# A message-passing layer in one kernel: source columns copied for every other pair only, and no second tiles

## The chip, the cores and the metric

The kernel runs on one core of one Trainium2 chip. The metric is the time of one execution on the device, in microseconds (us).

## The reference, cut to what matters

A graph has N = 12500 nodes with 64 features and E = 212500 edges with 32 features; the edges are sorted by their destination node. All is fp32. Each edge makes a message from its source row, its destination row and its own features; messages are summed by destination; each node is updated, added to its input and normalised:

```
msg_in   = concat(nodes[row], nodes[col], edge_features)      # 64 + 64 + 32
messages = relu(msg_in @ mW1 + mb1) @ mW2 + mb2               # hidden 128, out 64
agg      = segment_sum(messages, col, N)
upd      = relu(concat(nodes, agg) @ uW1 + ub1) @ uW2 + ub2
out      = layernorm(nodes + upd)
```

The kernel multiplies by mW2 after the sum, so that what is summed by destination is the hidden row of 128.

## The kernel before, in words

**A table of sources.** First, x @ mW1[0:64] is computed for all nodes and stored in device memory as `table_src` (12500 rows of 128). An edge's source share is then one row of 512 bytes.

**Tiles and pairs.** Edges go in tiles of 128; eight tiles are a *pair* p (1024 edges), and there are 208 pairs, 0 to 207. Pair 207 is short: four tiles and one of 20 edges. Four buffers (slots k = p mod 4) hold what belongs to a pair. Pairs 0 to 5 ("raw") take their source rows from x directly, and the loop with the table begins at pair 6.

**What each engine does for a pair p.** The loop is written out by hand as `step(it, k)` with p = 4 it + k, once per engine; each engine works through its own list in that order and waits on semaphores.
- GpSimd (`step` by L756): one indirect DMA per tile, each gathering 128 rows of `table_src` into `gath`; for pair p it first waits until the add of pair p - 4 has freed the slot (`hsum_made`).
- SP: loads the destination window, the edge features and the destinations of later pairs, and the row transfers of `load_rows` (L653 to L662).
- VectorE: the one-hot matrices (L1220, L1228), `add_gathered` (L1254), which adds `gath` to what TensorE made in `ps_pre` and writes `hid`, and the adding of a pair's sums to `agg` (L1279, L1280).
- ScalarE: ReLU on `hid` (L1061) and the copy of a destination window into `rhs` (L1023).
- TensorE: `pre` (L871) makes destination and edge shares of a pair in `ps_pre`, `summing` (L897, L899) sums `hid` by destination.

In step p VectorE adds pair p - 1, ScalarE applies ReLU to p - 1, TensorE sums p - 2 and makes `pre` of p + 1. From step 24 on, each four steps also carry a chunk of 256 nodes through the update (L942 to L953, L1110 to L1122, L1344, L1348); three chunks are left for the end.

**Column tiles.** GpSimd gathers not all eight tiles. From pair 11 on (`has_cols`, L452), the last tile's 128 sources are taken in another way. x lies transposed in SBUF (`xdeg`, a node is a column of 64), and the columns of the tile's sources are copied one by one into `col_x`, which TensorE multiplies by mW1[0:64] (L884) on top of `pre`. The 128 are shared: 12 by SP as rows of `table_src`, moved straight into the first 12 rows of the gather buffer, whose other rows are zero; 60 column copies by ScalarE; 56 by VectorE, 28 of them two steps ahead of the pair and 28 one step ahead. Copies are L512, in `copy_batch`; the column numbers come into registers from a table that VectorE and TensorE make in steps 6 to 8 (`col_f`, L1302; `col_tab`, L1307).

**Second tiles.** In every 16th pair (28, 44, ... 204: `is_two`, L422) the seventh tile is made of columns as well. Its 128 copies are spread over the 16 steps before, 8 a step, by ScalarE in even and by VectorE in odd steps (`copy_two`, L449), and VectorE's add of such a pair is in three parts (L1250 to L1254).

So the number of gathers that GpSimd issues for a pair is that of one line:

```
return rows_of(p) if is_last(p) else PT - has_cols(p) - is_two(p)
```

Of the kernel before, what the change touches and what calls it, by code (L numbers as in the profile page):

```python
# [26 lines left out]
ALU = mybir.AluOpType  # L27
# [3 lines left out]
P = 128  # L31
# [10 lines left out]
SLOTS = 4  # L42
# [42 lines left out]

EARLY = 16
COL_FROM = 11
COL_TILE = PT - 1
COL_ROWS = 12
COL_ACT = 60  # L90
# [3 lines left out]
DVE_FROM = COL_ROWS + COL_ACT  # L94
WORD = 4
COL_MADE = 6
TWO_EVERY = 16
TWO_AT = 12
TWO_FIRST = 28
TWO_TILE = COL_TILE - 1  # L100
TWO_PART = 8
TWO_PAIRS = list(range(TWO_FIRST, LAST_PAIR, TWO_EVERY))
TAB = -(-(PAIRS + 1 + len(TWO_PAIRS)) // 2)
LAST_ROWS = TILES - 1
LAST_TILES = ((LAST_ROWS, P), (TILES, TAIL))

GR = H + 1
SUM_ROWS = -(-(N + P) // P) * P

assert TWO_FIRST - TWO_EVERY - 1 >= COL_FROM - 2 and TWO_FIRST % TWO_EVERY == TWO_AT and TWO_AT % 2 == 0 and TWO_EVERY * TWO_PART == P  # L110
assert RAW + SLOTS < COL_FROM <= EARLY and COL_MADE + 4 < COL_FROM < SLOTS * LAG
assert SLOTS < RAW < 2 * SLOTS and sorted(ZEROS_ACT + ZEROS_DVE) == list(range(-(-(XN + 1) // XL)))
assert PAIRS == SLOTS * ITERS == SI * SR + 1 and 0 < TAIL < P and LAST <= NP == P and len(STAGES) == SLOTS
assert N == 2 * (CHUNKS * NP + LAST) and N == 4 * (XN * 2 * P + XLAST) and ENDS == 3
# [2 lines left out]
def gnn_kernel(nc, x, xT, srcT, dst, dstT, edgeT, mW1, mb1, mW2T, mb2, uW1, ub1, uW2, ub2, out):  # L117
# [4 lines left out]
    with ExitStack() as ctx:  # L122
        def sb(name, shape, dt=F32):
            return ctx.enter_context(nc.sbuf_tensor(name, shape, dt))
# [27 lines left out]
        col_f = sb("col_f", [P, 2 * TAB])  # L152
        col_tab = sb("col_tab", [P, 2, P], I32)
        col_x = sb("col_x", [D, SLOTS, P])
        two_x = sb("two_x", [D, 2, P])
        root = sb("root", [P, 1])

        ident = sb("ident", [P, P])
# [99 lines left out]
        pe_steps = sem("pe_steps")  # L258
        rhs_made = sem("rhs_made")
        cols_listed = sem("cols_listed")  # L260
        two_act = sem("two_act")
        two_dve = sem("two_dve")
        cols_turned = sem("cols_turned")
        cols_tabled = sem("cols_tabled")
        cols_act = sem("cols_act")
# [153 lines left out]

            return hid[:, r, j * D:(j + 1) * D] if r < SLOTS else raw_x[:, r - SLOTS, j, :]  # L420

        def is_two(p):  # L422

            return p in TWO_PAIRS

        def two_for(p):


            at = p + 2 + (TWO_AT - p - 2) % TWO_EVERY
            return at if is_two(at) else None  # L430

        def two_start(p):

            return (TWO_EVERY - 1 - (two_for(p) - 2 - p)) // 2 * TWO_PART

        def two_parts(p):


            return (TWO_PAIRS.index(p) + 1) * (TWO_EVERY // 2)

        def copy_two(eng, copy, p, first, done):

            at, start = two_for(p), first + two_start(p)
            regs = load_regs(eng, PAIRS + 1 + TWO_PAIRS.index(at), start, TWO_PART)
            of = [column(eng, reg, start + j >= COL_ROWS) for j, reg in enumerate(regs)]
            for col in of:
                eng.lower_ap(col)
            for j, col in enumerate(of):
                ins = copy(two_x[:, at // TWO_EVERY % 2, start + j:start + j + 1], col)  # L449
            ins.then_inc(done, 1)  # L450

        def has_cols(p):  # L452

            return COL_FROM <= p < PAIRS

        def col_tile(p):

# [1 line left out]

        def gathers_of(p):  # L460

            return rows_of(p) if is_last(p) else PT - has_cols(p) - is_two(p)

        def got(p):

# [12 lines left out]

        def has_rows(p):

            return COL_FROM <= p < LAST_PAIR

        def rows_got(p):

# [95 lines left out]
        def _(sp):  # L580
# [71 lines left out]
            def load_rows(p, k):  # L652

                if p == COL_FROM:
                    sp.wait_ge(cols_tabled, 4)
                sp.wait_ge(hsum_made, p - SLOTS + 1)
                if not has_rows(p - SLOTS):
                    sp.wait_ge(gath_zero, p - COL_FROM + 1)
                let(sp)
                for n, reg in enumerate(load_regs(sp, p, 0, COL_ROWS)):  # L660
                    src = sp.snap(reg, donate=True, min_val=0, max_val=N - 1)
                    sp.dma_start(gath[n:n + 1, k, COL_TILE * H:PW], table_src[bass.ds(src, 1), :]).then_inc(rows_in[k], 16)  # L662

# [131 lines left out]
        def _(pe):  # L795
# [57 lines left out]
            def pre(p, it, k):  # L853

                to = ps_pre[k % 2]
                pe.wait_ge(lhs_made, p + 1)
                pe.wait_ge(edge_in[k], it * 16 + 16)
                pe.wait_ge(rhs_made, p + 1)
                if is_raw(p):
                    pe.wait_ge(raw_copied, p + 1)  # L860
                    pe.wait_ge(raw_zero, 1)
                    for j in range(PT):
                        nc.tensor.matmul(to[:, j * H:(j + 1) * H], lhs[:, k, j * P:(j + 1) * P], rhs[:, k, :], start=True, stop=False)
                        mm = nc.tensor.matmul(to[:, j * H:(j + 1) * H], raw_t[:, j * P:(j + 1) * P], w_src[:, :], start=False, stop=True)
                    mm.then_inc(raw_pre, 1)
                    return
                pe.wait_ge(hsum_made, p - 1)
                for j, m in tiles_of(p):
                    by_cols = has_cols(p) and (j == col_tile(p) or j == TILES and is_last(p))
                    two = is_two(p) and j == TWO_TILE  # L870
                    mm = nc.tensor.matmul(to[0:m, j * H:(j + 1) * H], lhs[:, k, j * P:j * P + m], rhs[:, k, :], start=True,  # L871
                                          stop=not by_cols and not two)
                    if two:
                        pe.wait_ge(two_act, two_parts(p))
                        pe.wait_ge(two_dve, two_parts(p))
                        nc.tensor.matmul(to[0:m, j * H:(j + 1) * H], two_x[:, p // TWO_EVERY % 2, :], w_src[0:D, :], start=False, stop=True)
                    if by_cols:
                        if p == COL_FROM:
                            pe.wait_ge(col_zero, 1)
                        if j == col_tile(p):  # L880
                            pe.wait_ge(cols_act, col_batches(p) + is_last(p))
                            pe.wait_ge(cols_dve, 2 * col_batches(p))
                        of = col_x[:, k if j == col_tile(p) else PAIRS % SLOTS, 0:m]
                        mm = nc.tensor.matmul(to[0:m, j * H:(j + 1) * H], of, w_src[0:D, :], start=False, stop=True)  # L884
                return mm
# [16 lines left out]
            def step(it, k):  # L902
# [1 line left out]

                before = pair(it, k, 1)
                if it * SLOTS + k == COL_MADE + 1:
                    pe.wait_ge(cols_listed, 4)
                    for half in range(2):
                        ins = nc.tensor.transpose(ps_node[0:TAB, half * P:(half + 1) * P], col_f[:, half * TAB:(half + 1) * TAB], ident[:, :])
                    ins.then_inc(cols_turned, 1)  # L910
# [83 lines left out]
        def _(act):  # L994
# [75 lines left out]
            def step(it, k):  # L1070
# [9 lines left out]
                if has_cols(p + 2):  # L1080
# [4 lines left out]
                    for start in range(COL_ROWS + 2 * COL_LOAD, DVE_FROM, COL_LOAD):  # L1085
                        done = copy_batch(act, nc.scalar.copy, to, start, load_regs(act, p + 2, start, COL_LOAD))
                    done.then_inc(cols_act, 1)
                if p >= TWO_FIRST - TWO_EVERY - 1 and p % 2 == 0 and two_for(p):
                    copy_two(act, nc.scalar.copy, p, 0, two_act)
                if p + 2 >= COL_FROM and has_cols(p + 3):  # L1090
                    first_regs(p + 3)
                if p + 2 == LAST_PAIR:
# [52 lines left out]
        def _(dve):  # L1145
# [93 lines left out]
            def add_gathered(p, it, k):  # L1239
# [5 lines left out]
                    dve.wait_ge(rows_in[k], rows_got(p))  # L1245
                if is_last(p):
                    dve.wait_ge(last_made, len(LAST_TILES))
                if is_two(p):
                    at = slice(TWO_TILE * H, COL_TILE * H)
                    nc.vector.tensor_copy(hid[:, k, at], ps_pre[k % 2][:, at])  # L1250
                    at = slice(COL_TILE * H, PW)
                    nc.vector.tensor_tensor(hid[:, k, at], ps_pre[k % 2][:, at], gath[:, k, at], ALU.add)
                at = slice(0, (TWO_TILE if is_two(p) else rows_of(p)) * H)
                nc.vector.tensor_tensor(hid[:, k, at], ps_pre[k % 2][:, at], gath[:, k, at], ALU.add).then_inc(hsum_made, 1)  # L1254
                if COL_FROM <= p + SLOTS < COL_FROM + SLOTS:
                    dve.wait_ge(hsum_made, p + 1)
                    nc.vector.memset(gath[:, k, COL_TILE * H:PW], 0.0).then_inc(gath_zero, 1)

# [24 lines left out]
            def step(it, k):  # L1283
# [10 lines left out]
                at = place_sums(p - 3) if p >= 3 else None  # L1294
                if p == COL_MADE:
                    dve.wait_ge(idx_last_in, 16)
                    twos = slice(PAIRS + 1, PAIRS + 1 + len(TWO_PAIRS))
                    two_i = slice(TWO_FIRST * PT + TWO_TILE, LAST_PAIR * PT, TWO_EVERY * PT)
                    for at_f, at_i in ((twos, two_i), (slice(0, LAST_PAIR), slice(COL_TILE, LAST_PAIR * PT, PT)),
                                       (slice(LAST_PAIR, PAIRS + 1), slice(LAST_PAIR * PT + LAST_ROWS, LAST_PAIR * PT + LAST_ROWS + 2)),  # L1300
                                       (slice(2 * TAB - 1, 2 * TAB), slice(0, 1))):
                        nc.vector.tensor_copy(col_f[:, at_f], idx_all[:, at_i]).then_inc(cols_listed, 1)  # L1302
                if p == COL_MADE + 2:
                    dve.wait_ge(cols_turned, 1)
# [17 lines left out]
                if has_cols(p + 2):  # L1322
                    to = (k + 2) % SLOTS
                    held = load_regs(dve, p + 2, DVE_FROM, COL_DVE)
                    copy_batch(dve, nc.vector.tensor_copy, to, DVE_FROM, held).then_inc(cols_dve, 1)
                if p >= TWO_FIRST - TWO_EVERY - 1 and p % 2 == 1 and two_for(p):
                    copy_two(dve, nc.vector.tensor_copy, p, P // 2, two_dve)

            def tail(i):
                if i == 0:  # L1330
# [110 lines left out]
```

## Time and profile before

| | |
|---|---|
| median of three runs | 1902.92 us (1895.33 to 1903.43) |
| profiled execution | 1903.28 us |
| its span, first to last instruction | 1901.6 us |
| busy: TensorE, VectorE, ScalarE, GpSimd | 76%, 83%, 81%, 72% of the span |
| mean granted TensorE clock | 0.80 of 2.4 GHz |
| gathers of L756 | 1403, from 64.4 to 1850.1 us |

The profile calls TensorE PE (PEld its weight loads), VectorE DVE, ScalarE ACT, GpSimd POOL and SyncE SP. "Busy" leaves out register, branch, semaphore and DMA-issuing instructions. "Idle before" is the time in which an engine had no instruction before the one shown, and the arrow names what ended it; "issue" means that it waited for nothing that the profile shows. The chain of waits is followed back from the last instruction to whatever released each step.

### The profile page before, as it was taken

Reading aid. Unit: us, or ns where it says so; the run is one execution under the profiler, and the core shown is the slowest. Engines: PE = TensorE matmul, PEld = TensorE weight load, DVE = VectorE, ACT = ScalarE, POOL = GpSimd, SP = SyncE. Lnnn points to the kernel's source line nnn. Section 1 sums busy time; section 2 is a strip of 40 time slices with the busy share of each in tenths; the row PEclk is TensorE's granted clock in tenths of the full one; section 3 lists DMA queues with packets and bytes.
Section 4 is the critical chain, followed back from the end, with each engine's and each line's share of the span. In section 5 each row is a group of like instructions: output and inputs, shape, how many; then the busy total and the mean of one; then the engine's idle time right before and its main releaser. Section 6 shows DMA issues by size and latency. Waiting matters only on the chain.

```text
span 1901.6 us, 63311 instructions
## 1 busy us (share of the span) xinstructions
PE 1438.7 (76%) x8842; PEld 1339.0 (70%) x8842; DVE 1581.7 (83%) x13232; ACT 1543.4 (81%) x13345; POOL 1371.7 (72%) x1465
## 2 busy tenths in 40 slices
PE   6786777877877777777777787777777777777888
PEld 6676766766766776766776676666776767777777
DVE  5568888888888888888888888888888888888884
ACT  4258888888888888888888888888888888888884
POOL 7767777777777777777777777777777777777760
PEclk9898777778778878778877877888877878877775
DMA  9754444444444444444444444444444444444430
GB/s 229 195 128 123 116 124 116 117 125 116 115 118 122 115 123 117 121 118 115 126 116 120 118 114 119 119 113 113 125 113 113 118 118 114 126 116 117 123 107 7
DMA packets 123452, 228.54 MB, mean 120 GB/s; under 512 B 50895, under 2 KB 72426, under 8 KB 122576
## 3 DMA queue, kind: packets, MB, share of 16 engines
q1 hardware_dynamic: 68342, 125.25, 23.0%
q0 software_dynamic: 46432, 93.61, 20.2%
q10 hardware_dynamic: 8254, 5.59, 1.2%
q14 instruction: 348, 2.84, 0.5%
q8 instruction: 76, 1.25, 0.3%
HBM read 214.65 MB, written 9.60 MB: 118 GB/s over the span
## 4 chain that ended last, share of the span: by engine, by line
ACT 50%; DVE 14%; issue 11%; PE 9%; ACTq 8%; DVEq 4%; DMA 1%; SPq 1%
ACT col_x L512 41%; DVE col_x L512 8%; ACTq L494 7%; DVEq L494 4%; PE ps_sum L897 3%; ACT hid L1061 3%; ACT two_x L449 3%; PE ps_pre L871 2%; DVE lhs L1228 2%; DVE hid L1254 2%; ACT rhs L1023 1%; DMA table_src<-gath 1%; ACTq L510 1%; ACT sq L1115 1%; DVE xdeg L1280 1%
## 5 line engine op out<-in xcount | busy, mean ns | idle before, releaser
L756 POOL DMA_INDIRECT gath<-table_src,idx_all x1403 | 1323.9, 944 | 463.1 <-issue 418.8
L512 ACT COPY col_x<-xdeg 64x1 f32 x11840 | 1136.9, 187 | 117.2 <-issue 116.6
L897 PE MATMUL ps_sum<-onehot,hid 128*128 128x96 f32 x3322 | 584.5, 349 | 419.6 <-ACT rhs L1023 412.7
L897 PEld LDWEIGHTS ps_sum<-onehot,hid 128*128 128x128 f32 x3322 | 549.2, 258 | 459.0 <-issue 456.3
L512 DVE COPY col_x<-xdeg 64x1 f32 x11044 | 711.8, 135 | 141.7 <-issue 131.8
L871 PE MATMUL ps_pre<-rhs,lhs 128*128 128x128 f32 x3226 | 509.9, 324 | 10.7 <-DVE lhs L1228 8.1
L871 PEld LDWEIGHTS ps_pre<-rhs,lhs 128*128 128x128 f32 x3226 | 489.8, 239 | 14.3 <-DVE lhs L1228 9.4
L1228 DVE TENSOR_SCALAR_CACHE_REDUCE lhs<-lhs,place 96x1024 f32<-96x1024 int32 x208 | 262.8, 1264 | 57.1 <-PE ps_sum L804 37.8
L1254 DVE TENSOR_TENSOR hid<-ps_pre,gath 128x1024 f32<-128x1024 f32 x202 | 242.8, 1202 | 11.3 <-ACTq L1056 5.8
L1061 ACT ACTIVATE hid<-hid 128x1024 f32<-128x1024 f32 x202 | 211.8, 1049 | 11.8 <-DVE hid L1254 4.6
L1220 DVE TENSOR_TENSOR onehot<-ps_iota,dst_rel 128x768 f32<-128x768 f32 (+1 forms) x209 | 196.5, 941 | 0.1
L1023 ACT COPY rhs<-ps_sum 96x128 f32<-96x128 f32 x208 | 54.1, 261 | 127.2 <-issue 87.4
L899 PE MATMUL ps_sum<-ident,deg 96*128 96x96 f32 x416 | 107.0, 350 | 0.0
L449 DVE COPY two_x<-xdeg 64x1 f32 x768 | 55.0, 136 | 59.4 <-issue 59.3
L804 PE MATMUL ps_sum<-w_dst,xwin 65*96 65x128 f32 x416 | 94.9, 311 | 12.1 <-DMA xwin<-in_xT_dram 12.1
L884 PE MATMUL ps_pre<-w_src,col_x 64*128 64x128 f32 x396 | 97.5, 326 | 0.0
L899 PEld LDWEIGHTS ps_sum<-ident,deg 96*128 96x128 f32 x416 | 89.2, 265 | 0.2 <-issue 0.2
L449 ACT COPY two_x<-xdeg 64x1 f32 x768 | 80.2, 187 | 0.7 <-issue 0.4
L884 PEld LDWEIGHTS ps_pre<-w_src,col_x 64*128 64x128 f32 x396 | 59.3, 188 | 25.6 <-issue 2.9
L804 PEld LDWEIGHTS ps_sum<-w_dst,xwin 65*96 65x96 f32 x416 | 51.4, 162 | 36.0 <-DMA xwin<-in_xT_dram 12.5
L1279 DVE TENSOR_TENSOR agg<-agg,ps_sum 128x96 f32 x208 | 50.7, 244 | 12.8 <-PE ps_sum L899 7.3
L1280 DVE TENSOR_TENSOR xdeg<-xdeg,ps_sum 1x96 f32 x208 | 52.6, 253 | 6.4
(120 smaller groups left out, 631.3 us busy)
## 6 DMA issues: line engine op xcount, KB each, us to landing
lhs<-in_dst_dram SPq DMA_DIRECT2D x207, 384.0 KB
gath<-table_src SPq DMA_DIRECT2D x2352, 0.5 KB
lhs<-in_edgeT_dram SPq DMA_DIRECT2D x207, 128.0 KB
gath<-table_src,idx_all POOLq DMA_INDIRECT x1403
table_src<-gath SPq DMA_DIRECT2D x12, 512.0 KB, 8.2
xwin<-in_xT_dram SPq DMA_DIRECT2D x208, 24.0 KB
out_dram<-yout ACTq DMA_DIRECT2D x48, 64.0 KB, 2.1
xdeg<-in_xT_dram ACTq DMA_DIRECT2D x4, 512.0 KB, 11.0
```

What stands on the lines that cost most here:

```text
L449: ins = copy(two_x[:, at // TWO_EVERY % 2, start + j:start + j + 1], col)
L494: eng.load(regs[n:n + 32], col_tab[row:row + 1, half, start + n:start + min(n + 32, count)])
L512: ins = copy(col_x[:, k, start + n + j:start + n + j + 1], col)
L756: pool.indirect_dma_start(gath[0:m, k, j * H:(j + 1) * H], None, table_src, src_by_tile(p, j, m)).then_inc(gathered[k], 16)
L871: mm = nc.tensor.matmul(to[0:m, j * H:(j + 1) * H], lhs[:, k, j * P:j * P + m], rhs[:, k, :], start=True, stop=not by_cols and not two)
L884: mm = nc.tensor.matmul(to[0:m, j * H:(j + 1) * H], of, w_src[0:D, :], start=False, stop=True)
L897: nc.tensor.matmul(bank[:, 0:WIN], hid[0:m, k, j * H:(j + 1) * H], hot(k, j, m), start=(j == 0), stop=(m == TAIL or j == PT - 1))
L899: return nc.tensor.matmul(bank[:, P:P + WIN], deg[0:WIN, k:k + 1].broadcast_to([WIN, P]), ident[0:WIN, 0:WIN], start=True, stop=True)
L1061: nc.scalar.activation(h, h, ACT.Relu).then_inc(hid_made, 1)
L1220: ins = nc.vector.tensor_tensor(to, nums.broadcast_to([m, t, WIN]), at.broadcast_to([m, t, WIN]), ALU.is_equal)
L1228: nc.vector.tensor_scalar(whole, whole.bitcast(I32), place[0:WIN, cols(p, 1)], 0.0, ALU.is_equal, ALU.add, accum_out=deg[0:WIN, k:k + 1]). ...
L1254: nc.vector.tensor_tensor(hid[:, k, at], ps_pre[k % 2][:, at], gath[:, k, at], ALU.add).then_inc(hsum_made, 1)
```

## The change

Column tiles are made only for pairs 11, 13, 15, ... 207; the even pairs gather all eight tiles by GpSimd. For the pairs that keep them, the shares stay: 12 rows by SP, 60 columns by ScalarE, 56 by VectorE. Second tiles are gone altogether. What follows from this is adapted: the table of column numbers, and the clearing of gather buffers, which only pairs 11 and 13 need now (`first_rows`).

```
-TWO_PAIRS = list(range(TWO_FIRST, LAST_PAIR, TWO_EVERY))
-TAB = -(-(PAIRS + 1 + len(TWO_PAIRS)) // 2)
+COL_STEP = 2
+TAB = (PAIRS + 2) // 2
...
         def has_cols(p):
-            return COL_FROM <= p < PAIRS
+            return COL_FROM <= p < PAIRS and (p - COL_FROM) % COL_STEP == 0
...
         def gathers_of(p):
-            return rows_of(p) if is_last(p) else PT - has_cols(p) - is_two(p)
+            return rows_of(p) if is_last(p) else PT - has_cols(p)
...
         def has_rows(p):
-            return COL_FROM <= p < LAST_PAIR
+            return has_cols(p) and p < LAST_PAIR
+
+        def first_rows(p):
+            return has_rows(p) and not has_rows(p - SLOTS)
...
-                if not has_rows(p - SLOTS):
-                    sp.wait_ge(gath_zero, p - COL_FROM + 1)
+                if first_rows(p):
+                    sp.wait_ge(gath_zero, sum(first_rows(q) for q in range(COL_FROM, p + 1)))
...
                     if two:
-                        pe.wait_ge(two_act, two_parts(p))
-                        pe.wait_ge(two_dve, two_parts(p))
-                        nc.tensor.matmul(to[0:m, j * H:(j + 1) * H], two_x[:, p // TWO_EVERY % 2, :], w_src[0:D, :], start=False, stop=True)
...
-                if is_two(p):
-                    at = slice(TWO_TILE * H, COL_TILE * H)
-                    nc.vector.tensor_copy(hid[:, k, at], ps_pre[k % 2][:, at])
-                    at = slice(COL_TILE * H, PW)
-                    nc.vector.tensor_tensor(hid[:, k, at], ps_pre[k % 2][:, at], gath[:, k, at], ALU.add)
-                at = slice(0, (TWO_TILE if is_two(p) else rows_of(p)) * H)
+                at = slice(0, rows_of(p) * H)
...
-                if COL_FROM <= p + SLOTS < COL_FROM + SLOTS:
+                if first_rows(p + SLOTS):
                     dve.wait_ge(hsum_made, p + 1)
                     nc.vector.memset(gath[:, k, COL_TILE * H:PW], 0.0).then_inc(gath_zero, 1)
```

The list of column numbers (L1302) is made by two copies instead of four, and `copy_two` and its calls on ScalarE and VectorE go.

## Rows read from the trace of the kernel before

**Rows 1.** The page: span, busy time by engine, the chain by engine.
```profile
span 1901.6 us, 63311 instructions
...
PE 1438.7 (76%) x8842; PEld 1339.0 (70%) x8842; DVE 1581.7 (83%) x13232; ACT 1543.4 (81%) x13345; POOL 1371.7 (72%) x1465
...
ACT 50%; DVE 14%; issue 11%; PE 9%; ACTq 8%; DVEq 4%; DMA 1%; SPq 1%
```

**Rows 2.** The page's costliest groups: busy us, mean ns | idle before, releaser.
```profile
L756 POOL DMA_INDIRECT gath<-table_src,idx_all x1403 | 1323.9, 944 | 463.1 <-issue 418.8
L512 ACT COPY col_x<-xdeg 64x1 f32 x11840 | 1136.9, 187 | 117.2 <-issue 116.6
...
L512 DVE COPY col_x<-xdeg 64x1 f32 x11044 | 711.8, 135 | 141.7 <-issue 131.8
```

**Rows 3.** Who waited for whom, GpSimd: us in total, times, longest us.
```profile
POOL gath L756 <- issue: 418.8, 1334, 1.4
POOL gath L756 <- DVE hid L1254: 44.3, 69, 6.0
```

**Rows 4.** Timeline of GpSimd: start us, duration us, instruction, idle before.
```profile
64.37 0.94 POOL L756 DMA_INDIRECT gath<-table_src,idx_all  x1 [0.30 <-issue]
...
103.22 0.94 POOL L756 DMA_INDIRECT gath<-table_src,idx_all  x1 [0.30 <-issue]
110.21 0.94 POOL L756 DMA_INDIRECT gath<-table_src,idx_all  x1 [6.04 <-DVE hid L1254]
...
112.70 0.94 POOL L756 DMA_INDIRECT gath<-table_src,idx_all  x1 [0.30 <-issue]
...
178.91 0.95 POOL L756 DMA_INDIRECT gath<-table_src,idx_all  x1 [0.30 <-issue]
...
1850.14 0.94 POOL L756 DMA_INDIRECT gath<-table_src,idx_all  x1 [0.31 <-issue]
```

**Rows 5.** Stretches: each engine's busy us; last: granted clock, DMA share, GB/s.
```profile
90.00:105.00 15.00, 13.15 (x116) 12.75 (x115) 4.79 (x13) 4.03 (x6) 10.82 (x12) 1.00 0.49 127
...
800.00:1200.00 400.00, 301.97 (x1867) 280.38 (x1866) 345.86 (x3013) 345.07 (x3053) 295.77 (x314) 0.81 0.44 118
...
1851.00:1852.00 1.00, 1.00 (x11) 1.00 (x11) 0.97 (x4) 0.51 (x3) 0.08 (x1) 1.00 0.43 112
1852.00:1853.00 1.00, 1.00 (x11) 1.00 (x11) 0.31 (x6) 1.00 (x13) 0.00 (x0) 1.00 0.05 12
```

**Rows 6.** Timeline of ScalarE's window copies and VectorE's adds around 1012 us.
```profile
1012.00 0.26 ACT L1023 COPY rhs<-ps_sum 96x128 f32<-96x128 f32 x1 [0.34 <-issue]
...
1016.08 1.23 DVE L1254 TENSOR_TENSOR hid<-ps_pre,gath 128x1024 f32<-128x1024 f32 x1
...
1021.38 0.26 ACT L1023 COPY rhs<-ps_sum 96x128 f32<-96x128 f32 x1 [0.96 <-issue]
...
1025.62 1.21 DVE L1254 TENSOR_TENSOR hid<-ps_pre,gath 128x1024 f32<-128x1024 f32 x1
```

**Rows 7.** L512 alone (ns min/median/max, first and last start), and two timeline rows.
```profile
L512 DVE COPY col_x<-xdeg x11044: 130/135/148, 121.4 to 1867.9; 64x1 f32 x198
...
92.50 0.65 DVE L1302 CAST col_f<-idx_all 128x12 f32<-128x12 int32 x4
...
1010.38 5.22 SPq L662 DMA_DIRECT2D gath<-table_src  x12
```

**Rows 8.** Timeline at the end, from the ReLU of pair 206 on.
```profile
1870.48 1.06 ACT L1061 ACTIVATE hid<-hid 128x1024 f32<-128x1024 f32 x1
...
1878.58 0.56 DVE L1254 TENSOR_TENSOR hid<-ps_pre,gath 128x384 f32<-128x384 f32 x1 [0.97 <-ACT hid L1068]
1879.17 0.52 ACT L1061 ACTIVATE hid<-hid 128x384 f32<-128x384 f32 x1 [0.72 <-DVE hid L1254]
...
1880.39 3.62 PE L897 MATMUL ps_sum<-onehot,hid 128*128 128x96 f32 x16
...
1884.23 2.58 PE L897 MATMUL ps_sum<-onehot,hid 128*128 128x96 f32 x10
```

More of the change, by code:

```diff
@@ L96 @@
 COL_MADE = 6
[L97 to L101, printed above, removed]
-TWO_PAIRS = list(range(TWO_FIRST, LAST_PAIR, TWO_EVERY))
-TAB = -(-(PAIRS + 1 + len(TWO_PAIRS)) // 2)
+TAB = (PAIRS + 2) // 2
 LAST_ROWS = TILES - 1
@@ L108 @@
 SUM_ROWS = -(-(N + P) // P) * P
-assert TWO_FIRST - TWO_EVERY - 1 >= COL_FROM - 2 and TWO_FIRST % TWO_EVERY == TWO_AT and TWO_AT % 2 == 0 and TWO_EVERY * TWO_PART == P
-assert RAW + SLOTS < COL_FROM <= EARLY and COL_MADE + 4 < COL_FROM < SLOTS * LAG
+assert RAW + SLOTS < COL_FROM <= EARLY and (LAST_PAIR - COL_FROM) % COL_STEP == 0 and COL_MADE + 4 < COL_FROM < SLOTS * LAG
 assert SLOTS < RAW < 2 * SLOTS and sorted(ZEROS_ACT + ZEROS_DVE) == list(range(-(-(XN + 1) // XL)))
@@ L154, in gnn_kernel @@
         col_x = sb("col_x", [D, SLOTS, P])
-        two_x = sb("two_x", [D, 2, P])
         root = sb("root", [P, 1])
@@ L260, in gnn_kernel @@
         cols_listed = sem("cols_listed")
-        two_act = sem("two_act")
-        two_dve = sem("two_dve")
         cols_turned = sem("cols_turned")
@@ L420, in raw @@
             return hid[:, r, j * D:(j + 1) * D] if r < SLOTS else raw_x[:, r - SLOTS, j, :]
[L422 to L450, printed above, removed]
         def has_cols(p):
-            return COL_FROM <= p < PAIRS
+            return COL_FROM <= p < PAIRS and (p - COL_FROM) % COL_STEP == 0
         def col_tile(p):
@@ L869, in pre @@
                     by_cols = has_cols(p) and (j == col_tile(p) or j == TILES and is_last(p))
-                    two = is_two(p) and j == TWO_TILE
                     mm = nc.tensor.matmul(to[0:m, j * H:(j + 1) * H], lhs[:, k, j * P:j * P + m], rhs[:, k, :], start=True,
-                                          stop=not by_cols and not two)
-                    if two:
-                        pe.wait_ge(two_act, two_parts(p))
-                        pe.wait_ge(two_dve, two_parts(p))
-                        nc.tensor.matmul(to[0:m, j * H:(j + 1) * H], two_x[:, p // TWO_EVERY % 2, :], w_src[0:D, :], start=False, stop=True)
+                                          stop=not by_cols)
                     if by_cols:
@@ L906, in step @@
                 if it * SLOTS + k == COL_MADE + 1:
-                    pe.wait_ge(cols_listed, 4)
+                    pe.wait_ge(cols_listed, 2)
                     for half in range(2):
@@ L1087, in step @@
                     done.then_inc(cols_act, 1)
-                if p >= TWO_FIRST - TWO_EVERY - 1 and p % 2 == 0 and two_for(p):
-                    copy_two(act, nc.scalar.copy, p, 0, two_act)
                 if p + 2 >= COL_FROM and has_cols(p + 3):
@@ L1296, in step @@
                     dve.wait_ge(idx_last_in, 16)
[L1297 to L1301, printed above, removed]
+                    for at_f, at_i in ((slice(0, LAST_PAIR), slice(COL_TILE, LAST_PAIR * PT, PT)),
+                                       (slice(LAST_PAIR, 2 * TAB), slice(LAST_PAIR * PT + LAST_ROWS, LAST_PAIR * PT + LAST_ROWS + 2 * TAB - LAST_PAIR))):
                         nc.vector.tensor_copy(col_f[:, at_f], idx_all[:, at_i]).then_inc(cols_listed, 1)
@@ L1325, in step @@
                     copy_batch(dve, nc.vector.tensor_copy, to, DVE_FROM, held).then_inc(cols_dve, 1)
-                if p >= TWO_FIRST - TWO_EVERY - 1 and p % 2 == 1 and two_for(p):
-                    copy_two(dve, nc.vector.tensor_copy, p, P // 2, two_dve)
             def tail(i):
```

## The prediction

> **What bounds the kernel now.** I read the page first. GpSimd looks like the idlest engine, 72% busy against 83% and 81% for VectorE and ScalarE, and the chain of waits gives ScalarE half of the span and GpSimd no share at all [rows 1]. The costliest groups explain that chain: the column copies of L512 are 1136.9 us of ScalarE and 711.8 us of VectorE [rows 2]. Stopped there, one would say that halving the columns must help.
>
> Next is GpSimd's own waiting. The 1403 gathers of L756 are 944 ns each, and 1334 of them have idle time before them that waits for nothing the profile shows: 418.8 / 1334 = 0.31 us each, so it is part of the price of a gather and not a wait. The only other idle time is 44.3 us, at 69 gathers, until VectorE's add (L1254) frees a buffer [rows 3]. The timeline gives the pitch from start to start: 112.70 to 178.91 holds 53 pitches, 66.21 / 53 = 1.2492 us [rows 4]. So seven gathers are 8.74 us, and the mean pair takes (1850.14 - 110.21) us over 1370 pitches of about 7 a pair: from pair 10 to pair 207 it is 8.8 us. 1370 x 1.2492 = 1711.4 of the 1739.9 us are pitches, and 28.5 us are stalls. GpSimd is thus full to 98% from 110 to 1850 us, and the other engines keep up with it by a hair; the two limits lie together, and the chain happened to follow the one that ended last. Busy share hides this, since 0.30 us of each pitch are not counted as busy.
>
> **The change part by part.** (1) Gathers. Columns stay in pairs 11, 13, ... 207: 99 pairs instead of 197. Each of the 98 even pairs from 12 to 206 gathers its eighth tile again, and the 12 second tiles come back to GpSimd: 98 + 12 = 110, 1403 to 1513. A gather of eight in a pair is the same instruction as in pairs 6 to 9, whose 32 stand between 64.37 and 103.22 at (103.22 - 64.37) / 31 = 1.253 us [rows 4]. The cost of one more lies between 0.944 us (if the idle part could be squeezed out) and 1.253; I take 1.2492, the pitch of every unbroken stretch. 110 x 1.2492 = 137.4 us. No cover for it: only 28.5 us of stalls are there to be filled.
>
> (2) Where the last gather falls. The start does not move: the stall of 6.04 us at 110.21 is the wait for the add of pair 6, before any column is copied [rows 4]. The first gather of pair 10, at 110.21, is the 33rd. The 1513th starts 1480 pitches later if there is no further stall: 110.21 + 1480 x 1.2492 = 1959.0, against 1850.14. Do the stalls go? A buffer is free when the pair four back has been added. The mean pair will need 7.5 x 1.2492 = 9.37 us of GpSimd, while the consumers now hold 8.8 us with columns in every pair and lose half of that work. They gain on GpSimd, and its wait for L1254 goes. What is late next is the gather itself: VectorE's add will wait for it.
>
> (3) The column copies that go. ScalarE: 98 pairs x 60 copies x 96 ns (1136.9 / 11840) = 564 us; VectorE: 98 x 56 x 64 ns (711.8 / 11044) = 353 us [rows 2]; the second tiles' copies besides. I count nothing for all of it: GpSimd covers it. The copies that remain are uneven for ScalarE, all 60 in every other step. A full step from one window copy to the next takes 1021.38 - 1012.00 = 9.4 us with a second tile in it, and a VectorE step from add to add 9.5 [rows 6]; that is a spell about as long as the 9.37 of a pair, followed by a step without a copy, and four buffers lie between. VectorE's 56 stay 28 a step, as the second half of a pair's share falls into the next step.
>
> (4) The queues. SP issues 12 row transfers a pair, 5.22 us of its time [rows 7], in 98 pairs instead of 196; SP sets nothing, and this counts as nothing, with GpSimd as cover. Two of the four list copies of L1302 (0.65 us together) and two clears of gather buffers go, in the stretch before 134 us; the bound is 0.65 us either way, I take 0. The wait of SP on the cleared buffers now counts only pairs 11 and 13; behind it stand the row transfers of those pairs, and their rows are wanted two pairs later.
>
> (5) The end. Now 1901.6 - 1850.14 = 51.5 us pass from the last gather's start to the end, because the consumers lie almost four pairs behind. With the consumers waiting for GpSimd this shortens. Data of the last gather is in about 2.0 us after its start: the queues fall from 0.43 to 0.05 busy at 1852 [rows 5]. Pair 206's eighth gather starts three pitches earlier, 1955.25, and lands at 1957.25; add 1.23, ReLU 1.06 [rows 6, 8] to 1959.6; TensorE's summing of pair 206 holds it from 1880.39 to the start of pair 207's at 1884.23, 3.84: 1963.4 [rows 8]. Pair 207 has only three gathers, in at 1961.0, add 0.56 and ReLU 0.52 to 1962.1, hidden. From 1884.23 to the end are 17.4 us now, a fixed sequence: 1963.4 + 17.4 = 1980.8. So the end is 21.8 us behind the last gather's start.
>
> **The sum.** Span 1980.8, that is +137.4 for gathers, -28.5 for stalls, -29.7 for the end. The profiled run took 1903.28 for a span of 1901.6, 1.7 outside; 1980.8 + 1.7 = 1982.5, I say 1983. The profiled run is 0.4 us above the median of the three runs, which reach down to 1895.3, so the range needs some 8 us below.
>
> **A rule by which the gathers would quicken.** In the 31 pitches from 64.37 to 103.22 VectorE ran no column copy, the first is at 121.4 [rows 7]; from 112.70 to 178.91 it ran them in every pair; the pitch is 1.253 and 1.249 [rows 4]. The Trainium skill (SBUF — State Buffer, section SBUF: two separate sides) says that a VectorE fp32 copy from SBUF to SBUF takes the port pair that it shares with GpSimd, so that GpSimd can't write descriptors meanwhile. By that rule the gathers would quicken when half of the copies go; the trace does not agree, since a pitch without copies is no shorter.
>
> **Rivals.** (A) The pitch shortens: GpSimd's 0.30 us are lost to VectorE's copies or another engine's traffic, and half of it comes back. Place: before each gather. Pitch midway, (0.944 + 1.249) / 2 = 1.097: 110.2 + 1480 x 1.097 + 21.8 + 1.7 = 1757 us, faster than before. It decides below a pitch of (1901.6 - 110.2 - 21.8) / 1480 = 1.196 us, and counts as faster by over 0.5% below 1.189. For it: idle time without a named cause. Against: the constant pitch of [rows 4]. 5%, 3 of them below 1.189, 1 within 0.5%.
>
> (B) The stalls stay: ScalarE's heavy steps delay the adds, GpSimd waits as often as now. 28.5 us more: 2011; with half of them, 1997. For it: a step of 9.4 us in [rows 6]. Against: the step after it is light, and the buffers average over four pairs. 7%.
>
> (C) TensorE becomes the bound because it idles more and is granted the lower clock throughout. From 800 to 1200 it is busy 302 of 400 us at a granted clock of 0.81 [rows 5]: 0.755 x 8.8 = 6.6 us a pair; at 1.2 GHz, 0.5, at most 6.6 x 0.81 / 0.5 = 10.8 us a pair, over the 9.37. 196 x 1.4 = 274 more, up to 2257 us. Against: where it was busy 13.15 of 15 us it was granted 1.00, that is 2.4 GHz [rows 5], so a TensorE that falls behind gets its clock back. 3%.
>
> **How the numbers follow.** The forecast has 85%: 1974 (run spread and a warm TensorE in the end) to 1990. Half of (B) and a bit more are taken in: 1974 to 2004. A measurement of this kernel can tell about 0.5% from no change. Faster 0.03, same 0.01, slower 0.96, from A on one side and the forecast, B and C on the other.
>
> **What would show it.** In the changed kernel L756 must count 1513 at about 944 ns with 0.30 us before each, start at 64 and end near 1960, with GpSimd's wait for L1254 down to the 6 us at the start. VectorE's add should show waits for the gather's DMA, the chain should go through GpSimd or that DMA instead of ScalarE's copies, and the stretch after the last gather should be some 22 us long. L512 should count about 5960 copies on ScalarE and 5556 on VectorE. The forecast is wrong if the pitch falls under 1.2, or if GpSimd waits for L1254 through the whole loop.

## The result, and the profile after

The changed kernel takes 1981.9 us (median of 10 runs, 1976.6 to 1988.4), the kernel before in the same session 1903.8 (10 runs, 1892.4 to 1905.3). The ratio is 1.043, 95% interval 1.040 to 1.045: 4.3% slower. Forecast were 1983 us, 1974 to 2004. Five of the ten runs lie at 1976.6 to 1978.6 us and five at 1985.3 to 1988.4. The profiled execution took 1987.8 us, like the upper five, for a span of 1985.8; the span before was 1901.6.

Engine shares and chain on the page of the changed kernel, as in [rows 1]:
```profile
span 1985.8 us, 42882 instructions
...
PE 1510.6 (76%) x8622; PEld 1413.3 (71%) x8622; DVE 1174.4 (59%) x6948; ACT 915.2 (46%) x6697; POOL 1476.2 (74%) x1575
...
POOL 66%; issue 22%; PE 4%; DMA 3%; DVE 2%; ACT 1%; SPq 1%; ACTq 0%; DVEq 0%; POOLq 0%
```
ScalarE fell from 81% of the span to 46%, VectorE from 83% to 59%, and 20,000 instructions are gone; the kernel is slower all the same. The chain, half of which was ScalarE, now runs through GpSimd, and its "issue" is nearly all the 0.30 us ahead of each gather.

The costliest groups of the changed kernel that answer to [rows 2]; the gathers are L721 here, the column copies L477, VectorE's add L1207:
```profile
L721 POOL DMA_INDIRECT gath<-table_src,idx_all x1513 | 1428.3, 944 | 468.7 <-issue 454.4
...
L1207 DVE TENSOR_TENSOR hid<-ps_pre,gath 128x1024 f32<-128x1024 f32 x202 | 246.6, 1221 | 695.7 <-DMA gath<-table_src,idx_all 537.1
L477 ACT COPY col_x<-xdeg 64x1 f32 x5960 | 571.8, 187 | 68.3 <-issue 68.0
L477 DVE COPY col_x<-xdeg 64x1 f32 x5556 | 356.8, 136 | 28.5 <-issue 20.8
```
1513 gathers at 944 ns each, as counted. What GpSimd did before, waiting for the add, the add does now: it waits 537 us for gathers to land. GpSimd's own waits, against [rows 3]:
```profile
POOL gath L721 <- issue: 454.4, 1491, 0.3
POOL gath L721 <- DVE hid L1207: 13.2, 21, 7.2
```
The waits for the add are 13.2 us in place of 44.3, and 7.2 of them are the one stall at the start. The timeline of GpSimd, against [rows 4]:
```profile
65.33 0.94 POOL L721 DMA_INDIRECT gath<-table_src,idx_all  x1 [1.13 <-DMA table_src<-gath]
...
112.29 0.94 POOL L721 DMA_INDIRECT gath<-table_src,idx_all  x1 [7.16 <-DVE hid L1207]
...
1960.27 0.95 POOL L721 DMA_INDIRECT gath<-table_src,idx_all  x1 [0.30 <-issue]
```
From 112.29 to 1960.27 are 1480 pitches: 1848.0 / 1480 = 1.2486 us, unbroken. The last gather starts 110.1 us later than before; the end comes 84.2 later. One stretch, against the second row of [rows 5]:
```profile
800.00:1200.00 400.00, 309.15 (x1697) 288.45 (x1698) 238.93 (x1484) 190.93 (x1457) 302.21 (x321) 0.72 0.44 115
```
321 gathers in 400 us is the pitch again; TensorE was granted 0.72 instead of 0.81 and was still not the bound, since GpSimd never waited.

### The profile page after: what moved, and what is told of

It reads as the page before. It is cut to its first block, busy times and chain, and to the rows that moved or that the text cites. A ratio compares the mean times of both kernels' runs of the same rounds, so it can differ in the third digit from the quotient of the medians.

```text
span 1985.8 us, 42882 instructions
## 1 busy us (share of the span) xinstructions
PE 1510.6 (76%) x8622; PEld 1413.3 (71%) x8622; DVE 1174.4 (59%) x6948; ACT 915.2 (46%) x6697; POOL 1476.2 (74%) x1575
## 4 chain that ended last, share of the span: by engine, by line
POOL 66%; issue 22%; PE 4%; DMA 3%; DVE 2%; ACT 1%; SPq 1%; ACTq 0%; DVEq 0%; POOLq 0%
POOL gath L721 66%; DMA gath<-table_src,idx_all 2%; PE ps_sum L857 1%; DMA table_src<-gath 1%; DVE hid L1207 1%; PE ps_pre L835 1%; ACT col_x L477 1%; PE ps_pre L828 0%; PE ps_pre L829 0%; DVE col_x L477 0%; PE ps_pre L794 0%; SPq L542 0%; ACT hid L1014 0%; DMA lhs<-in_dst_dram 0%; ACTq L971 0%
## 5 line engine op out<-in xcount | busy, mean ns | idle before, releaser
L721 POOL DMA_INDIRECT gath<-table_src,idx_all x1513 | 1428.3, 944 | 468.7 <-issue 454.4
L835 PE MATMUL ps_pre<-rhs,lhs 128*128 128x128 f32 x3226 | 613.7, 368 | 235.4 <-DVE lhs L1186 232.4
L835 PEld LDWEIGHTS ps_pre<-rhs,lhs 128*128 128x128 f32 x3226 | 570.1, 274 | 267.3 <-DVE lhs L1186 263.4
L857 PE MATMUL ps_sum<-onehot,hid 128*128 128x96 f32 x3322 | 558.8, 339 | 205.5 <-ACT rhs L983 205.4
L1207 DVE TENSOR_TENSOR hid<-ps_pre,gath 128x1024 f32<-128x1024 f32 x202 | 246.6, 1221 | 695.7 <-DMA gath<-table_src,idx_all 537.1
L477 ACT COPY col_x<-xdeg 64x1 f32 x5960 | 571.8, 187 | 68.3 <-issue 68.0
L477 DVE COPY col_x<-xdeg 64x1 f32 x5556 | 356.8, 136 | 28.5 <-issue 20.8
L1068 ACT ACTIVATE upd<-ps_node,ub1c 128x256 f32<-128x256 f32 x47 | 22.3, 475 | 240.0 <-PE ps_node L903 240.0
L844 PE MATMUL ps_pre<-w_src,col_x 64*128 64x128 f32 x200 | 62.9, 404 | 0.0
L844 PEld LDWEIGHTS ps_pre<-w_src,col_x 64*128 64x128 f32 x200 | 39.2, 245 | 18.7 <-issue 14.3
L794 PE MATMUL ps_pre<-w_src,xdeg 128*128 128x128 f32 (+1 forms) x200 | 28.6, 310 | 16.4 <-ACT gath L990 9.4
```

What stands on the lines that cost most here:

```text
L477: ins = copy(col_x[:, k, start + n + j:start + n + j + 1], col)
L721: pool.indirect_dma_start(gath[0:m, k, j * H:(j + 1) * H], None, table_src, src_by_tile(p, j, m)).then_inc(gathered[k], 16)
L857: nc.tensor.matmul(bank[:, 0:WIN], hid[0:m, k, j * H:(j + 1) * H], hot(k, j, m), start=(j == 0), stop=(m == TAIL or j == PT - 1))
```

## The experiments

Ratios are to the kernel before, run on the same chip beside each kernel.

**1. The gathers without the change.** The kernel before, all its copies kept, with 110 spare gathers into space that nobody reads:
```
 for j, m in tiles_of(p)[0:gathers_of(p)]:
     ...
+for n in range(spares_of(p)):       # even p from 12 on: 1, with a second tile 2
+    ...
+    pool.indirect_dma_start(spare, None, table_src, src_by_tile(p, PT - 1 - n, P)).then_inc(gathered[k], 16)
```


> The kernel before, with all its column copies and second tiles, and 110 gathers more: each even pair from 12 on fetches its eighth tile's rows (and where it has a second tile, that tile's) into spare space that nobody reads. GpSimd's work is that of the changed kernel, the copies are those of before. Theory (GpSimd's pitch of 1.249 us sets the time): 1513 gathers, the last starts near 1960, and the time comes near the changed kernel's 1982, at 1980 to 1995, because the copies lie under the gathers whether they are there or not. Rival 1 (the changed kernel is slower for another reason, the lower clock of TensorE or the uneven steps of ScalarE): it stays near 1904, or well under 1960. Rival 2 (copies and gathers add up): above 2010.

Measured: 1984.4 us, ratio 1.046 (1.041 to 1.050), the changed kernel's time. Its chain has "POOL 62%; issue 21%" though ScalarE and VectorE copy as much as ever. So the gathers are the whole loss, and the 564 and 353 us of copies that the change removes are worth nothing while GpSimd covers them, in the loop.

**2. The change without its 98 added gathers in the even pairs.** The eighth tile of these pairs is left out of the sum.
```
-return rows_of(p) if is_last(p) else PT - has_cols(p)
+return rows_of(p) if is_last(p) else PT - (p >= COL_FROM)
```


> The changed kernel, but GpSimd gathers seven tiles in the even pairs too; the eighth tile of these pairs is left out of the sum (its buffer holds old rows), so 98 gathers go and nothing else: 1415. Theory: GpSimd still sets the time at 8.74 us a pair, last gather at 110.2 + 1382 x 1.2492 = 1837, and 25 us behind it the end, so 1860 to 1870, 122 below the changed kernel. Rival (TensorE at the lower clock or ScalarE's uneven steps hold the changed kernel at 9.4 us a pair): it stays above 1950.

Measured: 1857.3 us, ratio 0.980 (0.976 to 0.983), some 3 us below the range I had given: 125 us under the changed kernel, for 98 gathers of 1.249, 122 us. The last gather started at 1836.4, forecast 1837.

**3. The change with a fifth of its copies.**
```
-for n in range(0, len(regs), COL_GROUP):
+for n in range(0, COL_GROUP, COL_GROUP):
...
-nc.vector.memset(col_x[:, :, 0:COL_ROWS], 0.0).then_inc(col_zero, 1)
+nc.vector.memset(col_x[:, :, :], 0.0).then_inc(col_zero, 1)
```


> The changed kernel with all its gathers, but of each batch of column copies only the first six are made (12 by ScalarE and 12 by VectorE a pair with columns; the others are left out, their columns are zero). Theory: the same time as the changed kernel within 6 us (1975 to 1986), pitch of the gathers 1.249 as before. Rival 1 (ScalarE's full steps delay the adds): 20 us or more below. Rival 2 (VectorE's copies hold up GpSimd's writing of descriptors): the pitch falls under 1.245 us and the time by 1500 times the difference.

Measured: 1984.7 us, ratio 1.048 (1.044 to 1.051), the changed kernel's time. From its timeline of GpSimd, two starts that lie 45 gathers apart:
```profile
120.58 0.94 POOL L721 DMA_INDIRECT gath<-table_src,idx_all  x1 [0.30 <-issue]
...
176.77 0.94 POOL L721 DMA_INDIRECT gath<-table_src,idx_all  x1 [0.30 <-issue]
```
56.19 / 45 = 1.2487 us with 1194 copies by VectorE instead of 5556 or 11044. Neither ScalarE's uneven steps nor VectorE's copies touch the pitch: rivals A and B fall. The Trainium skill (SBUF — State Buffer, section SBUF: two separate sides) says that a VectorE fp32 copy from SBUF to SBUF keeps GpSimd from writing descriptors meanwhile. For copies of one element a partition, as these are, this run shows none of it: the pitch is 1.2487 us with a fifth of them and 1.2486 with all.

**4. The other part alone: columns in every pair, no second tiles.**
```
-COL_STEP = 2
+COL_STEP = 1
```


> One part of the change alone: columns in every pair from 11 on as before, but no second tiles: 1415 gathers. Theory: between two bounds. If GpSimd never waits, the last gather starts at 1837 and the end comes 25 to 50 us behind it, 1865 to 1890; if the consumers stay at 8.8 us a pair as before, the time stays at 1895 to 1905. The second tiles cost ScalarE and VectorE 8 copies in every other step each, so I expect part of that back: 1885. Rival (gathers alone count, at full price): 1904 + 12 x 1.249 = 1919.

> Columns in every pair, no second tiles, once more, to stand beside the two runs below: 1855 to 1860, as it was.

Measured: 1856.8 us, ratio 0.980 (0.976 to 0.983), and again 1855.5, ratio 0.974 (0.972 to 0.975). That is below both bounds of my first expectation: the last gather starts at 1838.2 as in the lower one, but the end takes 16.8 us where I had allowed 25 to 50. The change is two changes of opposite sign: leaving out the second tiles gains 2 to 2.6%, every other pair costs 125 us on top. This version beats both kernels. GpSimd's waits for the add in it:
```profile
POOL gath L721 <- DVE hid L1207: 8.2, 7, 6.3
```
Little but the start's stall is left: 12 gathers more than before, 15 us, and yet faster, because the other engines keep up.

**5 to 7. What the other engines need.** The changed kernel, that of experiment 4 and the kernel before, each with only four gathers a pair from pair 11 on, so that GpSimd can't set the time; the other tiles' source rows are left out:
```
-return rows_of(p) if is_last(p) else ...
+return rows_of(p) if is_last(p) else PT if p < COL_FROM else 4
```


> The changed kernel with only four gathers a pair from pair 11 on (5 us of GpSimd a pair); the other tiles' source rows are left out, old rows of the buffer are added in their place by the same add. GpSimd can no longer set the time, so this is what the other engines need with columns in every other pair. Theory (the halved columns are worth a lot, but under the gathers): far below the changed kernel, about 7.2 us a pair, 110 + 197 x 7.2 + 25 = 1555, and the changed kernel's gain is hidden in the difference to 1982. Rival (TensorE at its lower clock or ScalarE's full steps need 9 us or more a pair): above 1880.

> Columns in every pair, no second tiles, and only four gathers a pair from pair 11 on, the others left out. What the other engines need with all columns: theory 8.2 to 8.6 us a pair, just under GpSimd's 8.74, so 1750 to 1830; with columns in every pair GpSimd has some 0.1 to 0.5 us of lead a pair and no more. Rival (GpSimd is not what sets the kernel with columns in every pair): within 10 us of that kernel's 1857.

> The kernel before with its second tiles and only four gathers a pair from pair 11 on, the others left out. Theory (the second tiles put the other engines above GpSimd's 8.7 us a pair, so that they set the time of the kernel before): 1870 to 1900, nearly the time of the kernel before, for all that 590 gathers are gone. Rival (GpSimd sets the kernel before as well, and the second tiles cost something only at the end): below 1840.

Measured: 1637.8, 1801.5 and 1895.0 us; the last has a ratio of 0.998 (0.995 to 1.001) to the kernel before. The adds of these three (count, ns, first and last start), in this order:
```profile
L1207 DVE TENSOR_TENSOR hid<-ps_pre,gath x202: 557/1224/1226, 109.3 to 1614.2; 128x1024 f32<-128x1024 f32 x101
```
```profile
L1207 DVE TENSOR_TENSOR hid<-ps_pre,gath x202: 557/1224/1226, 110.8 to 1786.4; 128x1024 f32<-128x1024 f32 x101
```
```profile
L1254 DVE TENSOR_TENSOR hid<-ps_pre,gath x202: 557/1224/1226, 109.5 to 1879.3; 128x1024 f32<-128x1024 f32 x89, 128x768 f32<-128x768 f32 x12
```
201 pairs lie between the first and last add: 7.49 us a pair with columns in every other pair, 8.34 in every pair, 8.81 with second tiles besides. These means take in the quicker pairs at both ends; from the add of pair 20 to that of pair 200 the same traces give 7.55, 8.40 and 8.88. GpSimd with all its gathers needs 9.37, 8.74 and 8.7 in these three. The larger of the two numbers sets each kernel, 9.37, 8.74 and 8.88: with all their gathers the three kernels take 9.36, 8.72 and 8.88 between the same two adds. So in the kernel before GpSimd was not the bound, by 0.2 us a pair: 576 fewer gathers (827 instead of 1403) change nothing there. Halving the copies is worth 0.85 us a pair against columns in every pair, some 165 us, and all of it lies under GpSimd. My 7.2 was low, and the time I expected with it, 1555, by 83 us; the other two times fell in their ranges, and the rivals fell.

**8. Half as many second tiles.**
```
-TWO_EVERY = 16
-TWO_FIRST = 28
-TWO_PART = 8
+TWO_EVERY = 32
+TWO_FIRST = 44
+TWO_PART = 4
```


> The kernel before with a second tile in every 32nd pair (44, 76, ... 204) instead of every 16th, four copies a step: 1409 gathers, 6 fewer than without second tiles, 7.5 us of GpSimd. If the other engines still keep below 8.74 us a pair, it comes at 1845 to 1852, a little under the 1857 of columns in every pair without second tiles; if the copies put them over it, at 1865 to 1890. I expect the second, 1875: a copy costs its 0.10 us and each batch a register load besides.

Measured: 1858.6 us, ratio 0.977 (0.972 to 0.982), as without second tiles; neither expectation hit. Its last gather starts at 1829.6, 8.6 us before that of experiment 4, but its chain reads "ACT 57%": the copies are back on it and the end takes 22.8 instead of 16.8 us. So the two limits balance near a second tile in every 32nd pair, and the second tiles gain nothing over leaving them out.

**9 and 10. Other shares, 14 rows, 57 and 57 columns,** with second tiles in every 16th pair (9) and in every 32nd (10).
```
-COL_ROWS = 12
-COL_ACT = 60
-COL_LOAD = 20
+COL_ROWS = 14
+COL_ACT = 57
+COL_LOAD = 19
```


> The kernel before, second tiles in every 16th pair, with other shares of a column tile: 14 rows by SP, 57 columns by ScalarE, 57 by VectorE (12, 60, 56 before). Theory: ScalarE, which sets the kernel before, loses 3 copies of some 0.1 us a pair, the pair comes from 8.9 to 8.6 us, GpSimd with 1403 gathers sets the time again, last gather near 1822 to 1830: 1845 to 1860. If 3 copies are not enough: 1865 to 1885. If SP's two more rows, 0.8 us a pair, delay its loads: above 1900.

> Second tiles in every 32nd pair with the same shares, 14, 57 and 57. 1409 gathers, ScalarE with room: the last gather at 1829 to 1832 and the end 17 to 27 us behind it, 1848 to 1860, the same as columns in every pair without second tiles or up to 7 us below.

Measured: 3704.6 and 3654.8 us, ratios 1.945 (1.942 to 1.948) and 1.918 (1.915 to 1.921). No expectation came near; the "above 1900" of the first was for late loads by SP, not for this. L494 loads column numbers from the table into registers. That line in the kernel before (ns min/median/max):
```profile
L494 ACTq TENSOR_LOAD <-col_tab x688: 546/1282/1498, 118.5 to 1865.1; - x172
L494 DVEq TENSOR_LOAD <-col_tab x491: 595/1897/2175, 119.3 to 1866.0; - x164
```
and in the kernel with 14, 57 and 57 and second tiles in every 32nd pair:
```profile
L494 ACTq TENSOR_LOAD <-col_tab x688: 315/4118/4458, 120.5 to 3605.6; - x172
L494 DVEq TENSOR_LOAD <-col_tab x491: 347/6462/7218, 121.4 to 3619.5; - x164
```
The same number of loads of nearly the same size takes over three times as long on ScalarE and VectorE, in the median.

**11. Other shares, with batches at multiples of 4.** Second tiles as in experiment 8; ScalarE's last load takes what is left:
```
-COL_ACT = 60
+COL_ACT = 56
...
-load_regs(act, p + 2, start, COL_LOAD)
+load_regs(act, p + 2, start, DVE_FROM - start)
```


> Second tiles in every 32nd pair, shares 12 rows, 56 columns by ScalarE, 60 by VectorE; every batch of column numbers starts at a multiple of 4 in the table and has a multiple of 4 numbers (20, 20, 16 for ScalarE, 28 and 32 for VectorE). In the two kernels with shares of 14, 57 and 57 the loads of these numbers into registers went from 1.9 to 6.5 us on VectorE. If the odd starts and counts of the batches are the cause, this kernel's loads stay at 1.0 to 1.5 us on ScalarE and 1.9 to 2.2 on VectorE, and it takes 1846 to 1862. If any change of the shares away from 60 and 56 brings the long loads, above 2500. In the first case, against 1859 with 60 and 56: ScalarE has 0.4 us a pair more room, so GpSimd alone should set it: 1846 to 1852.

Measured: 1914.4 us, ratio 1.006 (1.004 to 1.008). The loads are short again:
```profile
L494 ACTq TENSOR_LOAD <-col_tab x688: 308/1259/1511, 121.0 to 1880.6; - x172
L494 DVEq TENSOR_LOAD <-col_tab x491: 344/1907/2655, 121.9 to 1884.3; - x164
```
So a change of shares as such is not what made them long. The time I expected was wrong: the chain of this kernel is "DVE 65%; DVEq 16%" with ScalarE at 1%, so four columns moved to VectorE made VectorE the bound. Of the shares tried, 60 and 56 are the best balanced.

## Why the prediction was right, point by point

**The bound.** That the chain's 50% of ScalarE must not be read as "fewer copies, less time" was right, and experiment 1 shows it. "The two limits lie together" was right to 0.2 us a pair; which of them was the larger I had left open: it was the other engines (8.88 against 8.7), so that the 98% of GpSimd was nearly, but not quite, a bound.

**Gathers, +137.4.** Right: 1513 of them at a pitch of 1.2486, and experiment 2 gives 125 us for 98. Part (1) holds with its upper price, 0.944 plus the idle part; in no pitch read here, 1.2486 to 1.253 us, is the idle part squeezed out.

**Stalls, -28.5.** Right in kind. Apart from 0.30 us at each, the waits for the add are 13.2 - 21 x 0.30 = 6.9 us, the start's stall, which I had kept. Experiment 4 shows where they had come from: without the second tiles, and with all columns kept, they are gone too.

**The start.** Forecast not to move; the 33rd gather started at 112.29 instead of 110.21. The first began 1.0 us later and the stall was 1.1 longer. Both lie before any column is copied, as part (2) said, so the profile gives no ground to blame the change, and in the other runs the first gather starts anywhere from 64.4 to 66.2; with the shorter pitch the last gather starts 1.3 us after the forecast 1959.0.

**The end, 21.8 forecast, 25.5 measured.** This term was mis-sized. The rows that answer to [rows 8], TensorE's sum of pair 204 and then from the add of pair 206 on:
```profile
1952.95 3.70 PE L857 MATMUL ps_sum<-onehot,hid 128*128 128x96 f32 x16 [5.45 <-ACT rhs L983]
...
1959.16 1.22 DVE L1207 TENSOR_TENSOR hid<-ps_pre,gath 128x1024 f32<-128x1024 f32 x1 [3.25 <-DMA gath<-table_src,idx_all]
...
1960.42 1.06 ACT L1021 ACTIVATE hid<-hid 128x1024 f32<-128x1024 f32 x1 [5.93 <-DVE hid L1207]
1960.58 3.73 PE L857 MATMUL ps_sum<-onehot,hid 128*128 128x96 f32 x16
...
1964.53 3.62 PE L857 MATMUL ps_sum<-onehot,hid 128*128 128x96 f32 x16
...
1968.37 2.58 PE L857 MATMUL ps_sum<-onehot,hid 128*128 128x96 f32 x10
```
Pair 206's last gather starts at 1956.53, three pitches before 1960.27, and the add at 1959.16: 2.6 us, not 2.0. And TensorE was not ready for pair 206 when its ReLU ended at 1961.5: it had pair 205's sum to do first, from 1960.58, and began pair 206's at 1964.53. From 1968.37 on the end is 17.4 us, as forecast. What I missed is the work of pair 207 that stands ahead of it: at 1952.95 TensorE ends an idle time of 5.45 us that a window copy of ScalarE ended, and that copy stood behind 80 column copies. Experiment 3 supports this. With a fifth of the copies it begins pair 206's sum 1.5 us after its last gather's start instead of 4.3, and its end takes 22.6 us at the same granted clock. So by these two traces the copies, which cost nothing in the loop, cost some 3 us at the end; the medians, 1984.7 and 1981.9, do not show it. It is not the unevenness of rival B: experiment 1, with copies in every pair, needs 24.8 us. The kernel of experiment 4 needed 16.8 us with no fewer copies in its last pairs, and a higher granted clock. Both kernels over 25 us that end 1 us before their last instruction, first the changed one, then that of experiment 4:
```profile
1959.80:1984.80 25.00, 21.44 (x88) 19.49 (x86) 5.53 (x20) 5.84 (x22) 1.11 (x2) 0.50 0.07 18
...
1829.00:1854.00 25.00, 17.57 (x116) 16.39 (x116) 11.34 (x66) 10.39 (x58) 7.75 (x9) 0.81 0.14 36
```
0.50 is the 1.2 GHz level. From the sum of pair 207 on, the same sequence takes 17.4 us in the first and 11.8 in the second: a TensorE at its higher clock in the end, which I had put into the range, is worth several us.

**The number.** That the median came within 1.1 us of 1983 is in part luck. It lies in the gap between the two groups of five runs. The one execution that was traced has a span of 1985.8 for the 1980.8 of the sum: 1.3 us by the later last gather and 3.7 by the end. What parts the two groups is not shown. Both lie within the range.

**The copies and the queues, 0.** Right for the copies by experiments 1 and 3, but for the 3 us at the end; no run tests the queues apart.

**Rivals.** A fell with the pitch of 1.2486 us, and experiment 3 shows that VectorE's copies are not its cause. B fell with GpSimd's waits. C fell because GpSimd, not TensorE, sets the loop, though TensorE was granted only 0.72 there. My reason against C, that a TensorE which falls behind gets its clock back, does not hold everywhere: over the end it was busy 21.4 of 25 us and granted 0.50 throughout.

## What to carry to other kernels

Count an engine's pitch from start to start, not its busy share: a gather of 0.944 us busy costs 1.249, and an engine at 72% can be full to 98%. Where two limits lie within a few per cent, as here, moving work from one to the other can lose at once, and the chain of waits names only the one that happened to end last; to know both, measure each with the other's work taken out, as in experiments 5 to 7. Take a change apart before judging it: its smaller half, leaving out the second tiles, was the gain.

## What the runs showed of the hardware

A load of registers from the table in SBUF takes 1.3 us for 20 numbers on ScalarE and 1.9 for 28 on VectorE (medians) when batches start at multiples of 4 and have a multiple of 4 numbers. In the kernels with 14, 57 and 57, ScalarE loads 19 numbers at a time, from starts 33, 52 and, for the next pair, 14. Two of the loads of one step in experiment 10, from start 33 and from start 52 (ns):
```profile
L494 ACTq TENSOR_LOAD <-col_tab x1: 4282/4282/4282, 1006.8 to 1006.8; - x1
...
L494 ACTq TENSOR_LOAD <-col_tab x1: 1757/1757/1757, 1013.8 to 1013.8; - x1
```
The count is the same; 52 is a multiple of 4, and 33 is not. So it goes all through the run: of the loads of 19, two in three take 4.0 to 4.5 us and the third 1.7. VectorE loads 28 numbers from start 71 and 29 from 99, and each takes 6.2 to 7.2 us, though 28 were loaded before as well. VectorE in that kernel, ahead of its batch of 28:
```profile
1003.72 1.78 DVE L512 COPY col_x<-xdeg 64x1 f32 x28 [5.12 <-issue]
```
So a start that is not a multiple of 4 made these loads long, and the long loads about doubled the kernel's time. A count that is not a multiple of 4 costs less: 1.7 us for 19 from start 52 against 1.3 for 20, and on SP, from start 0, 1.36 for 14 against 0.93 for 12. Other starts were not measured, and what such a load does in the longer time is not shown.
